# Moving the breaks in a stream of matrix products to the bank changes

### Which function is being tuned?

```python
h = gelu(gelu(cond @ W0 + b0) @ W1 + b1)
att = softmax(h @ W2 + b2)                              # (32, 8)
y = einsum('boi,bih->boh', einsum('bk,koi->boi', att, cond_weight), x) + (att @ bias_k)[:, :, None]
xf = y.reshape(-1, 2048)                                # 32 * 128 tokens
routing = softmax(xf @ gate_w.T, axis=1)                # (4096, 8)
in_scale, out_scale = routing @ in_channel_scale, routing @ out_channel_scale
out = x + ((xf * in_scale) @ sign(weight).T * out_scale + bias).reshape(x.shape)
```

### Which lines change?

Where the breaks lie.

`ROUTE_AT` goes from 67 to 63 and `SCALE_AT` from 77 to 95 (in the first block, which still loads its weights, the in scale stays at 77). VectorE's z of the next sample is split in two, with the finish of piece 2 between. Ahead of the loop 12 fillers come before the gate turn and 13 behind the routing's transpose. The fillers behind the loop are others.

```diff
-    ROUTE_AT = 67
-    SCALE_AT = 77
+    ROUTE_AT = 63
+    SCALE_AT = 95
+    FIRST_SCALE_AT = 77
...
             gate_chunks(0)
+            keep_warm(12)
             gate_turn(0)
...
             keep_warm(16)
             route_transpose(0)
+            keep_warm(13)
             pe.wait_ge(stacked, 1)
...
-                    if m == SCALE_AT:
+                    if m == (FIRST_SCALE_AT if loading else SCALE_AT):
                         in_scale(q, nxt)
 
             steps(pe, step)
 
-            flat = signs[:, 0, 0, :]
-            for lanes, times in ((16, 10), (32, 9)):
-                line = flat.rearrange("p (a l s) -> p l a s", l=lanes, s=RUN)
-                to = ring[0][:, :].rearrange("p (l a s) -> p l a s", l=lanes, s=RUN)
-                for _ in range(times):
-                    nc.tensor.matmul(to, halves[1][:, 0, 0, :], line, start=True, stop=True)
+            order = signs[:, 0, 0, :].rearrange("p (a l s) -> p l a s", l=LANES, s=RUN)
+            to = spare[:, :].rearrange("p (l a s) -> p l a s", l=LANES, s=RUN)
+            pe.wait_ge(out_scale_ready, NB * B)
+            for ahead in (0, 1):
+                for i in range(7):
+                    if i == ahead:
+                        for g in range(NG):
+                            nc.tensor.matmul(ring[g][:, 0:P], stack[rows(g), 0, 0:P], routeT[1][rows(g), :],
+                                             start=True, stop=True)
+                    nc.tensor.matmul(to, halves[1][:, 0, 0, :], order, start=(i == 0), stop=(i == 6))
...
-            def z_halves(q, odd):
-                z_product(q, 0)
-                for g in range(1, NG):
-                    z_product(q, g)
-                    low(q, odd, g - 1)
-                low(q, odd, NG - 1)
+            def z_halves(q, odd, first, last):
+                for g in range(first, last + 1):
+                    if g < NG:
+                        z_product(q, g)
+                    if g > 0:
+                        low(q, odd, g - 1)
...
-            z_halves(0, 0)
+            z_halves(0, 0, 0, NG)
...
-                    z_halves(q, nxt)
+                    z_halves(q, nxt, 0, NG // 2)
                 finish(b, odd, 2)
+                if more:
+                    z_halves(q, nxt, NG // 2 + 1, NG)
```

### What does the profiler show before the change?

The page is one execution under the profiler, slowest core; times in us unless marked ns, Lnnn a source line. Parts: engine busy times, 40 slices in busy tenths (PEclk is TensorE's granted clock), DMA queues, the critical chain, the costliest instruction groups (busy, mean ns, idle before and its releaser), DMA issues.

```text
span 1150.2 us, 19549 instructions
## 1 busy us (share of the span) xinstructions
PE 1144.9 (100%) x6995; PEld 953.0 (83%) x6995; DVE 581.6 (51%) x1433; ACT 212.2 (18%) x430; POOL 187.2 (16%) x164
## 2 busy tenths in 40 slices
PE   8999999999999999999999999999999999999999
PEld 6888888888888888888888888888888888888887
DVE  5545555445565445555454654455554546544541
ACT  5921011111111110111111111111111111111110
POOL 4311011111011110111110111101111101111010
PEclk8999999999999999999999999999999999999999
DMA  9921221111211211211112112112111121121100
GB/s 332 386 101 53 66 72 52 65 57 55 75 57 57 72 53 62 75 54 60 57 55 75 57 57 75 54 57 75 57 57 57 55 75 61 53 75 56 57 37 37
DMA packets 50966, 87.54 MB, mean 76 GB/s; under 512 B 5476, under 2 KB 9732, under 8 KB 50951
## 3 DMA queue, kind: packets, MB, share of 16 engines
q1 hardware_dynamic: 50208, 87.21, 22.1%
q10 hardware_dynamic: 742, 0.11, 0.1%
HBM read 53.72 MB, written 33.58 MB: 76 GB/s over the span
## 4 chain that ended last, share of the span: by engine, by line
PE 98%; DMA 1%; ACT 1%; POOL 0%; issue 0%; ACTq 0%; DVE 0%; POOLq 0%
PE main L610 81%; PE ring L483 8%; PE small L495 3%; PE ring L520 2%; PE spare L483 1%; PE ring L529 1%; PE small L502 1%; DMA bias_part_table<-results 1%; PE ring L640 0%; PE main L540 0%; ACT signs L343 0%; PE small L506 0%; ACT bias_rows L357 0%; ACT L395 0%; PE ring L552 0%
## 5 line engine op out<-in xcount | busy, mean ns | idle before, releaser
L610 PE MATMUL main<-signs,halves 128*128 128x512 f32 x4096 | 945.0, 388 | 0.0
L610 PEld LDWEIGHTS main<-signs,halves 128*128 128x128 f32 x4096 | 763.0, 188 | 153.4 <-issue 0.7
L308 POOL TENSOR_TENSOR xs<-xs,bias_rows 128x512 f32<-128x512 f32 x128 | 174.3, 1394 | 900.3 <-PE spare L483 892.5
L725 DVE TENSOR_TENSOR results<-main,out_scale 128x512 f32<-128x512 f32 x128 | 88.3, 689 | 287.5 <-PE main L610 224.4
L676 DVE TENSOR_TENSOR y<-ring,bias_y 128x512 f32<-128x512 f32 (+1 forms) x128 | 76.8, 622 | 218.6 <-PE ring L483 215.8
L729 DVE TENSOR_TENSOR results<-results,xs 128x512 f32<-128x512 f32 x128 | 105.8, 826 | 13.7 <-POOL xs L308 0.5
L349 ACT ACTIVATE halves<-y 128x512 fp32r<-128x512 f32 x128 | 79.8, 633 | 164.2 <-DVE y L688 164.2
L483 PEld LDWEIGHTS ring<-mixed,xs 128*128 128x128 f32 x896 | 105.0, 192 | 3.7 <-DVE mixed L660 1.4
L362 ACT ACTIVATE gate_parts<-small 128x128 f32<-128x128 f32 x32 | 8.8, 276 | 537.5 <-PE small L495 537.5
L483 PE MATMUL ring<-mixed,xs 128*128 128x128 f32 x896 | 105.7, 275 | 1.2 <-DVE mixed L660 1.2
L683 DVE TENSOR_TENSOR halves<-y,halves 128x512 fp32r<-128x512 f32 x128 | 88.0, 688 | 9.1 <-ACT halves L349 3.0
(11 more groups left out here) (87 smaller groups left out, 200.0 us busy)
## 6 DMA issues: line engine op xcount, KB each, us to landing
xs<-in_x SPq DMA_DIRECT2D x128, 256.0 KB, 3.1
out<-results SPq DMA_DIRECT2D x128, 256.0 KB, 2.5
w_loaded<-in_ffn_wT SPq DMA_DIRECT2D x16, 1024.0 KB, 8.4
bias_y<-bias_table SPq DMA_DIRECT2D x30, 64.0 KB, 3.5
out_scale<-in_scales SPq DMA_DIRECT2D x1, 512.0 KB, 4.8
mix_w<-in_mixT SPq DMA_DIRECT2D x1, 512.0 KB, 5.6
mlp_in<-in_mlp SPq DMA_DIRECT2D x1, 217.0 KB, 2.5
gate<-in_gate_w SPq DMA_DIRECT2D x1, 64.0 KB, 2.4
```

What stands on the lines that cost most here:

```text
L308: nc.gpsimd.tensor_tensor(xs[odd][:, columns(n)], xs[odd][:, columns(n)], bias_rows[:, columns(n)], ALU.add).then_inc(x_biased, 1)
L610: done = nc.tensor.matmul(main[n % 2][:, :].rearrange("p (l a s) -> p l a s", l=LANES, s=RUN), halves[odd][:, k, half, :], signs[:, n, k, ...
L725: nc.vector.tensor_tensor(results[n % 2][:, :], main[n % 2][:, :], out_scale[:, columns(n)], ALU.mult).then_inc(scaled, 1)
```

### What were the times without the change?

| what | before |
|---|---|
| time, median of 3 runs | 1152.91 us (1152.38 to 1154.48) |
| the profiled execution, its span | 1151.97 us, 1150.2 us |
| TensorE products busy (share of the span) | 1144.9 us (100%) |
| VectorE / ScalarE / GpSimd busy | 51% / 18% / 16% |
| mean granted TensorE clock | 0.997 |
| TensorE idle for gate_parts (L502), once, ahead of the loop | 0.6 us |
| TensorE idle for routeT (L520), once, ahead of the loop | 0.8 us |
| store of a result: issue to landing, median | 2.5 us |

### Faster or slower?

Change in run time: +0.41%.

The changed kernel took 1157.42 us (median of 5 runs, 1157.11 to 1158.63) against 1152.91 us: a ratio of 1.0041, with a 95% interval of 1.0026 to 1.0055. It is slower by 4.5 us. The profiled execution took 1157.33 us with a span of 1155.5 us; before, the span was 1150.2 us. It had a mean granted clock of 0.999 and the other four 0.997, so what follows on the clock holds for that one execution.

The account below looks back on a forecast made before the run. TensorE, busy for 100% of the span, was taken to bound the kernel. The sum 1152.9 - 1 (blocks) - 1.2 (clock) - 1 (end) = 1149.7 us was rounded up to 1150.0 us, range 1146.0 to 1152.8.

Parts of the forecast that it names:

- the finish amid z: In the blocks: VectorE's z comes 4.1 us later, within 4.17 us of idle time, and main0 stays free in time.
- The clock ahead of the loop: Ahead of the loop: fillers in TensorE's waits save some 2 us if the clock stays up; at 60%, 1.2 us.
- The end: Behind the loop: fourteen products and eight small ones take about 4.2 us, against 5.18 us for 19: 1 us less.
- The steady blocks: In the blocks: moving two breaks to bank changes saves 0 to 0.06 us a block, about 1 us in all.
- The way to slower that the forecast named: In the blocks: weight loads stopped twice, 0.1 us a block, and the clock falls anyway: about 1155.5 us; slower 0.07.

### Why was the prediction wrong?

- **The main cause is a wait in the first block that the forecast never looked at.** The forecast said that the finish amid z keeps the PSUM bank free in time and costs nothing, and took that from a steady block alone. This is the step that failed. A finish also waits for its result buffer: piece 2 needs the store of piece 0 to have landed. In the first block that store is issued at 51.0 us behind the weight loads and takes 8.26 us, so VectorE stood until 59.4 us with half of z undone; the last z, its halves and the last signs came late, TensorE waited 4.4 us for signs and then ran at a granted clock of 0.51 for 3 us. With the finish put back behind z in the first block the last 40 products ahead of the second block's y break began 2.49 us earlier and took 9.35 us in place of 10.86; together that is 4.0 us. Three runs show the cause: with that finish put back the changed kernel took 0.9994 (0.9985 to 1.0004) of the time before; with z split around the finish in the first block alone, nothing else changed, the kernel before took 1.0037 (1.0024 to 1.0049); with the split kept and that store issued at 40.9 us the changed kernel took 0.9981 (0.9971 to 0.9991). With the early store 1.3 of the 4.0 us stayed; whether the finish amid z costs them by its place, without any wait, isn't shown.
- **The clock ahead of the loop: it stayed up, but that was worth nothing, and isn't shown to be the fillers' doing.** It stayed at 1.00 in the stretch where it had been 0.50 to 0.73, and the first y break came 2.6 us earlier, a little more than the 2 us forecast. The failed part is that this lead counts to the end. The weights land until about 56 us and their signs follow; with the fillers alone 0.7 us of the lead were left at the second y break, and the kernel took 1.0001 (0.9991 to 1.0010) of the time before. The forecast also took the dip of one trace for a fixed part of the kernel. Two profiles without the new fillers (the kernel before with z split in the first block alone, and with the in scale moved alone) show 1.00 in that stretch, too, and the same break at 32.6 and 32.5 us, against 32.7 with the fillers. That the fillers hold the clock is likely, not shown: with them the mean granted clock was 0.999 or 1.000 in all 30 timed runs of three kernels (the finish put back, the early store, the fillers alone), while 10 of 34 runs of the kernel before had 0.997. The changed kernel's own five, with a dip behind the wait for signs, had 0.997 to 0.999.
- **The end: right.** 1 us was forecast from the fillers behind the loop, 0.98 us came, by the spans.
- **The steady blocks: a saving of 0 to 0.06 us a block was forecast, and it isn't settled.** The profile after shows 35.13 us a block against 35.07 before, and 2.41 us lost over 30 periods, 0.36 of them in one gap of TensorE's issue at the loop's exit, which the profiles of four of the other kernels, the one with the fillers alone among them, show too (0.3 to 0.6 us). But the very same loop ran at 35.19 us with the finish put back in the first block and at 35.00 us with the early store; the loop of the kernel before ran at 35.07 us and, with the first block's z split, at 35.20 us in two periods of three and 35.07 in every third. So these differences of some 0.1 us are not read off the code of the loop. The shortest period seen of the changed loop is 0.07 us under the 35.07 seen of the one before in three profiles, just above what was forecast, but 35.00 was seen in one execution alone.
- **The way to slower that the forecast named** (the break's wait and the bank's wait stopping the weight loads twice) isn't seen: between the products around them the route break and the in scale took 0.07 and 0.59 us in a block of the changed kernel, as before (0.06 and 0.59), and with the route break alone moved to the bank change the steady period stayed at 35.07 us, in one execution.

### What carries over to other kernels?

When work is put in front of other work on an in-order engine, list every wait of the moved piece, buffer reuse too, and read when each ends in the first block as well as in a steady one: among the loads there a store that takes 2.5 us elsewhere took 8. A lead won ahead of a stretch that is bound by loads is taken back at the end of that stretch; ask when the last load lands before counting it. And a loss of 0.1 us a block, or a dip of the clock, in one profile wants another execution, or the same loop in another kernel, before it is put down to the change.

### What was not expected of the hardware?

The same loop runs at one of several paces, mostly through a whole execution: 35.00, 35.13 and 35.19 us a block for the changed loop, 35.07 and 35.20 for the one before, all at a granted clock of 1.00. It can change within one, too: with z split in the first block of the kernel before, two periods of 35.20 and one of 35.07 us took turns. The pace shows in the products between breaks: 32 of them behind the route break took 7.21 us in one run of the changed loop and 7.32 us in another, 225 and 229 ns each. What sets it, no run here shows.

The clock's dip ahead of the loop is not a fixed part of the kernel before either: two profiles of the same head without fillers show none, and its 19 timed runs beside the kernels with the early store and with the fillers alone had mean granted clocks between 0.997 and 1.000, at times from 1150.95 to 1153.65 us that overlap at all of them. The Trainium skill, page "TensorE: Matmul & The Clock Gate", section "What's actually happening", says that the window in which the chip watches TensorE's activity runs freely and isn't reset when a kernel starts; a dip that comes in some executions and not in others agrees with that.
